# Row tiles of attention, cross attention and experts pipelined against each other

**Profile.** The page is one execution under the profiler, slowest core; times in us unless marked ns, Lnnn a source line. Parts: engine busy times, 40 slices in busy tenths (PEclk is TensorE's granted clock), DMA queues, the critical chain, the costliest instruction groups (busy, mean ns, idle before and its releaser), DMA issues.

```text
span 163.6 us, 2976 instructions; the slowest of 8 cores (159.6 to 163.6 us)
## 1 busy us (share of the span) xinstructions
PE 140.1 (86%) x1149; PEld 91.7 (56%) x1149; DVE 83.5 (51%) x273; ACT 69.6 (43%) x131; POOL 37.3 (23%) x57
## 2 busy tenths in 40 slices
PE   0599989699968868989999996998878999999980
PEld 0236446687723424725555543554454899999970
DVE  0073366688696887237773743335964422121134
ACT  3058585223764837423425254311361485323310
POOL 8405048202730001850244251002002000000002
PEclk9999999999995999999999999999999999999998
DMA  4999999910000000000000000000000000000001
GB/s 116 233 308 318 336 348 317 352 69 4 2 0 0 0 0 0 4 0 0 2 2 4 0 4 0 4 0 0 0 0 0 0 4 2 0 0 4 0 0 32
DMA packets 2656, 10.08 MB, mean 62 GB/s; under 512 B 433, under 2 KB 1105, under 8 KB 2258
## 3 DMA queue, kind: packets, MB, share of 16 engines
q1 hardware_dynamic: 2498, 9.62, 18.6%
q10 hardware_dynamic: 144, 0.26, 0.6%
HBM read 9.75 MB, written 0.13 MB: 60 GB/s over the span
## 4 chain that ended last, share of the span: by engine, by line
PE 67%; DVE 15%; issue 6%; ACT 5%; DMA 3%; POOL 2%; POOLq 0%; DVEq 0%; ACTq 0%
PE bank L1372 10%; PE bank L1354 10%; PE bank L1191 7%; PE bank L952 4%; PE bank L1204 4%; PE bank L947 3%; DMA w_in<-in_w_in 3%; PE bank L1165 3%; PE bank L1237 3%; DVE stats L661 2%; PE bank L981 2%; DVE hid_mem L816 2%; DVE hmax L820 1%; ACT decay_mem L447 1%; PE bank L1329 1%
## 5 line engine op out<-in xcount | busy, mean ns | idle before, releaser
L391 POOL TENSOR_TENSOR rstd<-var,minus_half 128x2 f32<-128x2 f32 (+1 forms) x12 | 7.5, 624 | 86.6 <-DVE var L666 86.4
L849 DVE CUSTOM_DVE_ANT_0 level_mem<-bank,s_pack_sel 128x256 bf16<-128x256 f32 (+1 forms) x32 | 16.5, 555 | 13.7 <-PE bank L1191 13.6
L447 ACT ACTIVATE level_mem<-bank 128x512 f32<-128x512 f32 (+2 forms) x30 | 12.6, 435 | 22.0 <-PE bank L1354 16.9
L947 PE MATMUL bank<-warm 128*128 128x512 bf16 x78 | 20.4, 395 | 0.0
L1372 PEld LDWEIGHTS bank<-experts,level_mem 128*128 128x128 f32 x144 | 18.6, 191 | 1.0 <-ACT level_mem L447 0.2
L1372 PE MATMUL bank<-experts,level_mem 128*128 128x128 f32 x144 | 18.9, 276 | 0.0
L1354 PE MATMUL bank<-x5T,experts 128*128 128x256 f32 x72 | 18.5, 382 | 0.0
L1191 PE MATMUL bank<-chan_mem 32*128 32x256 f32 (+1 forms) x64 | 16.3, 521 | 1.0 <-DVE smax L849 1.0
L930 DVE SCALAR_TENSOR_TENSOR hq_mem<-bank,gates,hq_mem 128x128 f32<-128x128 f32 x16 | 5.6, 350 | 18.7 <-PE bank L1372 18.7
L447 ACT ACTIVATE decay_mem<-bank 128x896 f32<-128x896 f32 (+1 forms) x12 | 9.3, 809 | 12.1 <-PE bank L1204 10.1
L1354 PEld LDWEIGHTS bank<-x5T,experts 128*128 128x128 f32 x72 | 12.4, 191 | 1.5 <-ACT x5T L447 0.5
(11 more groups left out here) (244 smaller groups left out, 251.5 us busy)
## 6 DMA issues: line engine op xcount, KB each, us to landing
experts<-in_w SPq DMA_DIRECT2D x3, 1536.0 KB, 21.6
s_pack_ffn<-in_pack_ffn SPq DMA_DIRECT2D x1, 768.0 KB, 10.9
s_pack_cross<-in_pack_cross SPq DMA_DIRECT2D x1, 748.0 KB, 13.1
s_pack_lev<-in_pack_lev SPq DMA_DIRECT2D x1, 576.0 KB, 8.6
s_pack_mem<-in_pack_mem SPq DMA_DIRECT2D x1, 560.0 KB, 12.0
s_pack_att<-in_pack_att SPq DMA_DIRECT2D x1, 512.5 KB, 14.2
s_pack_out<-in_pack_out SPq DMA_DIRECT2D x1, 448.0 KB, 9.6
s_pack_bc<-in_pack_bc SPq DMA_DIRECT2D x1, 320.0 KB, 6.7
```

The source lines that it names most:

```text
L391: pool.tensor_tensor(rstd[:, k - 1, tt], var[:, k - 1, tt], minus_half[:, tt], ALU.pow).then_inc(rstd_ready[k - 1], 1)
L447: return nc.scalar.activation(out_, in_, func, **kw)
L849: V.tensor_tensor_reduce(out=masked_scores[:, p % 4, 0:keys], in0=place_bank(p)[:, 0:keys], in1=tri_q[:, T - keys:], scale=1.0, scalar=NEG ...
L947: mmul(bank[free][:], warm[:, 0:P], warm[:], start=True, stop=True)
```

**Timings so far.**

| what | before |
|---|---|
| device time, median of 3 runs | 165.64 us (164.66 to 165.94) |
| the profiled execution: its time | 165.39 us |
| the profiled execution: span of its slowest core | 163.6 us |
| PE busy | 140.1 us (86%), 1149 matmuls |
| DVE busy | 83.5 us (51%), 273 instructions |
| ACT busy | 69.6 us (43%), 131 instructions |
| POOL busy | 37.3 us (23%), 57 instructions |

**Computes.**

```python
# x: (4, 512, 128); 16 heads of 8; 8 experts of width 512, top 2, and one shared expert
k, q, v = (proj(W) for W in (W_key, W_query, W_value))
scores = jnp.einsum('bhqd,bhkd->bhqk', q, k) * hd ** (-0.5)
scores = jnp.where(causal, scores, -jnp.inf)
out = jnp.einsum('bhqk,bhkd->bhqd', softmax(scores), v)   # self attention
x = layernorm(x + out @ W_proj.T * c ** (-0.5))
scores = jnp.einsum('bhqd,bhkd->bhqk', Q, K) / np.sqrt(DK)   # cross: Q of x, K and V of 32 context rows
x = layernorm(x + softmax(scores) @ V @ wo.T + bo)
shared = silu(x @ shared_w1.T) @ shared_w2.T
h = jnp.einsum('td,ehd->teh', x, experts_w1)
expert_out = jnp.einsum('teh,edh->ted', silu(h), experts_w2)
x = layernorm(x + shared + jnp.einsum('ted,te->td', expert_out, gates))
```

**Patch.** Every step of the second layer is issued by row tile. The scores of tile 0 go first, for all four quads, then those of tile 1. Tile 0's projection, norm and cross attention stand between the score steps of tile 1, in one ring of three PSUM banks that all of these steps take in turn. Tile 0's nine experts stand between tile 1's projection, norm and cross attention, and tile 1's nine experts come last. One `expand` is now four matmuls of 128 moving columns for one tile; the turned scores and the weighing of values are split by tile as well, from 16 matmuls for a quad to 8 for tile 0 and 16 for tile 1. The keys, queries and values of the second half are projected between the score steps. All diagonals are cleared by GpSimd. The router's exponent goes from ScalarE to GpSimd (a power of e), and ScalarE loads the table of Exp and that of Silu once more among the experts. All `keep_warm` calls from the attention's end to the experts are gone.

```diff
-    places = []
-    for g in range(QUADS):
-        for u in range(NU):
-            for i in range(GROUPS):
-                places.append(("s", g, u, i))
-                if g >= 1 and u == 0 and i == 1:
-                    places.append(("m", g - 1, 0, 0))
-    places.append(("m", QUADS - 1, 0, 0))
+
+    steps = [(g, u) for u in range(NU) for g in range(QUADS)]
+    between = {
+        0: [[], [], [], [("K", 0)]],
+        1: [[], [], [], [("Q", 0)]],
+        2: [[], [], [], [("K", 1)]],
+        3: [[], [], [], [("Q", 1), ("V", 0)]],
+        4: [[], [], [], [("pvT", 0)]],
+        5: [[("attT", 0)], [("x4", 0)], [], [("x4T", 0)]],
+        6: [[("cs", 0)], [], [], [("pT", 0)]],
+    }
+    places = [("s", 0, 0, i) for i in range(GROUPS)]
+    for n in range(STEPS - 1):
+        more, (g, u) = between[n], steps[n + 1]
+        places += [("s", g, u, 0), *more[0], ("s", g, u, 1), ("m", *steps[n]), *more[1],
+                   ("s", g, u, 2), *more[2], ("s", g, u, 3), *more[3]]
+    places += [("m", QUADS - 1, 1), ("co", 0), ("coT", 0), ("x5", 0), ("pvT", 1), ("x5T", 0), ("attT", 1), ("gate", 0)]
+    places += [(kind, 1) for kind in ("x4", "x4T", "cs", "pT", "co", "coT", "x5", "x5T", "gate")]
     return places
...
+            def mask_diagonals(n):
+                pairs_ = (slice(0, GROUPS),) if n < QUADS else (slice(0, 2), slice(2, 4))
+                for k, heads in enumerate(pairs_):
+                    pool.wait_ge(exp_done, exps_by(n) - len(pairs_) + k + 1)
+                    bits = diagonals(n, heads).bitcast(I32)
+                    pool.tensor_tensor(bits, bits, live[:, None, None].broadcast_to([P, heads.stop - heads.start, 2, OWN]),
+                                       ALU.mult).then_inc(live_pool, 1)
+
+            def gate_powers(u):
+                pool.wait_ge(gsub_ready, u + 1)
+                pool.tensor_tensor(gexp[:, u], euler[:], glog[:, u], ALU.pow).then_inc(gexp_ready, 1)
+
+            for n in range(5):
+                mask_diagonals(n)
+            rstd_of(4, 0, slice(0, 1))
+            for n in range(5, STEPS):
+                mask_diagonals(n)
+            rstd_of(5, 0, slice(0, 1))
+            pool.wait_ge(euler_set, 1)
+            gate_powers(0)
+            rstd_of(4, 1, slice(1, 2))
+            rstd_of(5, 1, slice(1, 2))
+            gate_powers(1)
+            rstd_of(6, 0, slice(0, 1))
+            rstd_of(6, 1, slice(1, 2))
...
+            def hidden(x):
+                act.wait_ge(h_ps, x + 1)
+                if x >= 3:
+                    act.wait_ge(e_ps, x - 2)
+                do(act_h[:, x % 3], tiles(bank[4 + x % 3][:]), ACT.Silu).then_inc(h_act, 1)
...
+            exponents(0)
+            copy_keys(0)
+            exponents(1)
+            copy_queries(0)
+            exponents(2)
+            copy_keys(1)
+            exponents(3)
+            copy_queries(1)
+            spread_values(source("V", 0)[:, 0:Q], 1).then_inc(copied, 1)
+            copy_weighed(0)
+            exponents(4)
+            copy_turned("attT", 0, attT)
+            act.wait_ge(drained, drained_by("x4", 0))
+            do(x4raw[:], source("x4", 0)[:, 0:P], ACT.Copy).then_inc(copied, 1)
+            exponents(5)
+            copy_turned("x4T", 0, x4T)
+            cross_exponents(0)
+            exponents(6)
+            copy_cross_weights(0)
+            exponents(7)
+            copy_turned("coT", 0, catt)
             act.preload_act_table(ACT.Silu)
...
-            for n in range(2 * SLICES):
-                e, half = divmod(n, 2)
-                if n == 4:
-
-                    act.wait_ge(gsub_ready, 1)
-                    do(gexp[:], glog[:], ACT.Exp).then_inc(gexp_ready, 1)
-                    act.preload_act_table(ACT.Silu)
-                act.wait_ge(h_ps, n + 1)
-                if e >= 2:
-                    act.wait_ge(e_ps, NU * (e - 1))
-                do(act_h[:, e % 2, 2 * half:2 * half + 2], tiles(bank[(0, 1, 6, 7)[n % 4]], Q),
-                   ACT.Silu).then_inc(h_act, 1)
+            copy_weighed(1)
+            copy_turned("x5T", 0, x5T)
+            hidden(0)
+            copy_turned("attT", 1, attT)
+            hidden(1)
+            hidden(2)
+            copy_turned("x4T", 1, x4T)
+            hidden(3)
+            hidden(4)
+            act.preload_act_table(ACT.Exp)
+            cross_exponents(1)
+            act.preload_act_table(ACT.Silu)
+            copy_cross_weights(1)
+            hidden(5)
+            hidden(6)
+            hidden(7)
+            copy_turned("coT", 1, catt)
+            hidden(8)
+            copy_turned("x5T", 1, x5T)
+            for x in range(9, UNITS):
+                hidden(x)
...
+            row_maxima(1, 1, 0)
+            row_maxima(1, 1, 1)
+            with_maxima(0, 1)
+            row_maxima(1, 1, 2)
+            row_maxima(1, 1, 3)
+            share_of_sums(0)
+            row_maxima(2, 1, 0)
+            row_maxima(2, 1, 1)
+            with_maxima(1, 1)
+            V.bn_stats(stats[:, 3, 0], source("x4", 0)[:, 0:P]).then_inc(drained, 1)
+            dve.wait_ge(drained, drained_by("x4", 0))
+            chain(V.bn_aggr(mv[:, 3, 0], stats[:, 3, 0]))
+            V.tensor_scalar(var[:, 3, 0:1], mv[:, 3, 0:1, 1], EPS * D * D, None, ALU.add).then_inc(var_ready[3], 1)
+            row_maxima(2, 1, 2)
+            dve.wait_ge(copied, copied_by("x4", 0))
+            norm_apply(4, 0, (0,), lambda t: x4raw[:], x4)
+            row_maxima(2, 1, 3)
+            row_maxima(3, 1, 0)
+            cross_scores(0)
+            row_maxima(3, 1, 1)
+            with_maxima(2, 1)
+            cross_maxima(0)
+            row_maxima(3, 1, 2)
+            row_maxima(3, 1, 3)
+            with_maxima(3, 1)
+            cross_sums(0)
+            cross_scaled(0)
+
+            def held(kind, u):
+                here = source(kind, u)
+                return lambda t: here[:, 0:P]
+
+            norm_stats(5, (0,), held("x5", 0))
+            norm_apply(5, 0, (0,), held("x5", 0), x5, drained)
+            share_of_sums(1)
+            gate_logits(0)
+            norm_stats(4, (1,), held("x4", 1), EPS * D * D)
+            gate_ranks(0)
+            norm_apply(4, 1, (1,), held("x4", 1), x4, drained)
+            add_expert(0)
+            gate_shares(0)
+            add_expert(1)
+            cross_scores(1)
+            add_expert(2)
...
+                for t in range(2 * u + 2):
+                    first = max(u * P, t * OWN)
+                    for i in range(GROUPS):
+                        last = mmul(bank[4 + i][:, t * P:t * P + (u + 1) * P - first],
+                                    kT[group(i, GROUP), g // 2, t * P:(t + 1) * P],
+                                    q2[group(i, GROUP), g, first:(u + 1) * P], start=True, stop=True)
+                last.then_inc(st_ps, 1)
...
+                order = ((0, 1), (1, 0))[s] if u == 0 else ((0, 1, 2, 3), (1, 2, 3, 0))[s]
+                for t in order:
+                    if t >= 2 * u:
+                        pe.wait_ge(live_pool, exps_by(n))
+                    first = max(u * P, t * OWN)
+                    width = (u + 1) * P - first
+                    for j in range(GROUPS):
+                        last = mmul(bank[3][32 * j:32 * j + 32, base + P - width:base + P], vpad[:, t, 4 * g + j],
+                                    prob[:, n % 2, j, t * P:t * P + width], start=s == 0 and t == 0, stop=s == 1 and t == 0)
+                last.then_inc(pv_done, 1)
...
+            def expand(x):
+                u, e_ = divmod(x, SLICES)
+                if x == 0:
+                    pe.wait_ge(experts_loaded, 16 * 3)
+                    pe.wait_ge(exp_done, exps_by(STEPS - 1))
+                if e_ == 0:
+                    pe.wait_ge(copied, copied_by("x5T", u))
+                if x >= 3:
+                    pe.wait_ge(h_act, x - 2)
+                for c in range(FC):
+                    last = mmul(bank[4 + x % 3][:, c * P:(c + 1) * P], experts[:, e_, c * P:(c + 1) * P],
+                                x5T[:, u * P:(u + 1) * P], start=True, stop=True)
+                last.then_inc(h_ps, 1)
+
+            def contract(x):
+                e_ = x % SLICES
+                pe.wait_ge(h_act, x + 1)
+                if x >= 2:
+                    pe.wait_ge(e_added, x - 1)
+                for c in range(FC):
+                    last = mmul(bank[(3, 7)[x % 2]][:, 0:P], act_h[:, x % 3, c],
+                                experts[:, e_, FF + c * P:FF + (c + 1) * P], start=c == 0, stop=c == FC - 1)
+                last.then_inc(e_ps, 1)
...
+            pe.wait_ge(copied, copied_by("Q", 1))
+            fill(2, 1, 0)
+            turn_attention(0)
+            fill(2, 1, 1)
+            maxima(1, 1, 1)
+            add_attention(0)
+            fill(2, 1, 2)
+            turned(5)
+            fill(2, 1, 3)
+            weigh(4)
+            turn_x4(0)
+
+            fill(3, 1, 0)
             pe.wait_ge(kv_blk, 2)
...
-            def expand(n):
```

(177 more changed lines are left out.)

534 lines of the change are left out of this document (228 added, 306 removed).

**Effect.** New time over old: 1.062, so slower.

| | time, median (lowest to highest) | ratio, 95% interval |
|---|---|---|
| before | 165.23 us (164.66 to 165.94) | |
| after | 175.47 us (174.58 to 175.92) | 1.062 (1.053 to 1.070) |

The kernel became 6.2% slower. First the page of the kernel after: the span, the busy share of TensorE and its granted clock in 40 slices.

A forecast was written before the change was run, and what follows sets the result against it. TensorE was taken to bound all three stages, partly with unread matmuls and waits. Terms of -9.35, about -1, +2.4, +0.4 and +3 us, together -4.5 us, took 165.6 to about 161.1 us, range 156.5 to 166.2.

The forecast's parts named there:

- TensorE bounds all three stages, but not with useful work: Self attention's end to first expert: TensorE busy 16.95 of 20.1 us, 6.2 us of it unread matmuls; 9.35 us can be filled.
- The chains hidden: Between self attention and first expert: the other tile's work fills TensorE while it waits for other engines' chain, -9.35 us.
- the idle time in self attention: Within self attention: about -1 us of the 1.94 us in which TensorE is idle.
- Small matmuls (+2.4 us): Turned scores and weighing: 64 more small matmuls at 0.04 us each, +2.4 us.
- expand (+0.4 us): 72 more expand matmuls, +0.4 us.
- Stalls (+3 us): VectorE in self attention's second half, tile 0's serial chain before its first expert, and two further ScalarE table loads: +3 us.
- The strongest way to the other side: Ring delays tile 1's four steps 1.5 us each, tile 0's chain exposed 5 us: 167.5 us; slower by over 1% had 0.13.

**Why the prediction was wrong.**

The prediction was 161.1 us (156.5 to 166.2), with a 0.73 chance of faster; the kernel took 175.5 us against 165.2 us. The main cause is TensorE's granted clock: in tile 1's score steps it falls to half, 1.2 GHz, at 93 to 97 us and stays there until 117 to 125 us. Cores that lost it had a median span of 170.8 us, the few that kept it 160.1 us. Two things that the change did to these steps bring the fall about: it sets most of the small score matmuls (32 of 128 rows) one by one between matmuls of full height, and it leaves at most one unread matmul in a step, where the kernel before has two to four for each quad of heads. With the score matmuls put back into adjacent pairs and four unread matmuls at each of tile 1's maxima, and nothing else changed, the clock stayed at full on all 32 cores of four executions and the kernel took 161.2 us. Each alone was not enough: the four unread matmuls kept the clock on 24 of 32 cores (176.5 us), the pairs alone on 53 of 80 (167.4 us), and the kernel after has 5 of 32.

Point by point:

- **What bounds the kernel.** "TensorE bounds all three stages, but not with useful work" was right. The step that failed is what the sum made of it: TensorE's work was reordered and its unread matmuls taken out, and the granted clock was not a term. The rows said 1.00 for the clock in each stage; that this would stay so with other matmuls was assumed in silence, and cost 10.7 us (170.8 against 160.1). With 14 unread matmuls taken out of the self attention of the kernel before, the clock was lost on 24 of 32 cores and the time rose to 170.7 us. The 25 unread matmuls between self attention and experts, which the forecast counted as 6.2 us to be filled, were not taken out alone in any run.
- **The chains hidden and the idle time in self attention (-9.35 and -1 us).** Right in kind, and in size as a total. From the first score matmul to the first expert the kernel before, core 3, needs 57.0 us, and from there to the end 37.2 us:

```profile
69.40:126.40 57.00, 51.27 (x452) 27.71 (x450) 32.48 (x104) 20.56 (x37) 13.31 (x19) 1.00 0.00 1
126.40:163.60 37.20, 32.55 (x220) 30.28 (x220) 10.47 (x41) 13.42 (x21) 1.09 (x2) 0.98 0.02 5
```

  and a core at full clock with two unread matmuls at each of tile 1's maxima, 49.0 and 44.1 us:

```profile
65.70:114.70 49.00, 47.21 (x527) 26.50 (x526) 25.93 (x91) 18.09 (x36) 15.16 (x17) 1.00 0.01 2
114.70:158.80 44.10, 38.51 (x322) 36.48 (x322) 17.81 (x67) 15.28 (x26) 5.42 (x6) 1.00 0.01 4
```

  Counted from the first score matmul, tile 0's experts start 8.0 us sooner, and the second stretch grows by 6.9 us, since tile 1's projection, norm and cross attention now stand in it. Net 1.1 us, on cores without clock loss. TensorE's idle time over both stretches fell from 10.4 to 7.4 us and its unread matmuls from 11.9 to 4.8 us, together 10.1 us. But the busy time of the other matmuls rose by 9.0 us, where the sum had 2.8 us for more matmuls and 3 us for stalls.
- **Small matmuls (+2.4 us) and expand (+0.4 us).** The first was mis-sized and in the wrong place. Its price, 0.04 us, is that of a record, and 64 float32 matmuls are 128 records, so its own working gives 4.8 us. At full clock the turned scores and the weighing are busy for 6.6 + 3.3 + 5.3 + 2.4 = 17.6 us against 11.0 + 7.4 = 18.4 us before, so the 64 more matmuls cost nothing. The cost was in matmuls that the sum took as unchanged: the 512-key scores, 15.6 instead of 10.6 us, as most of them no longer run in pairs. These 5.0 us are where most of the gain at full clock went: with the pairs restored they took 11.4 us, and the median span at full clock fell from 160.1 to 156.8 us, 4.6 us under that of the kernel before. `expand` cost 0.7 us. The remaining 3 to 4 us of the 9.0 are spread over many small groups, and no run separates them.
- **Stalls (+3 us).** VectorE's row maxima and the table loads were named. In the first of the two stretches of the core at full clock, which holds all score steps, TensorE sat idle for 1.8 of 49.0 us, where the kernel before had 1.9 of 23.8 us idle within self attention alone: no new stalls show. With tile 1's exponent turned into a copy and its two table loads left out, in a kernel with 25 more unread matmuls, cores at full clock moved by 0.3 us. The loads are not even more than before, seven in either kernel: two of them stood around the router's exponent, which has moved to GpSimd.
- **The strongest way to the other side** was the ring of three banks, with 167.5 us. The side was right, the mechanism was not: the ring still has three banks in the runs with 156.8 and 158.2 us at full clock.

The forecast number, 161.1 us, is that of the change with its order repaired and 13 more unread matmuls (161.2 us), and the 4.5 us of gain forecast are close to the 4.6 us of the cores at full clock with pairs. Both agreements are chance: the terms for the small matmuls and for the stalls did not come, and the change as made has two costs that the sum did not hold, 5.0 us of score matmuls no longer side by side and 10.7 us of half clock.

What stays open: why lone score matmuls make the clock fall. Besides using 32 of TensorE's 128 rows, they come with transposes between them, and no run tells the two apart. In the run that put unread matmuls between single scores, 22 of 32 cores lost the clock in spite of 25 more of them than in the kernel after, so the number of unread matmuls alone does not decide. The counts of cores come from different chips: 24 of 32 was measured on one, 53 of 80 and 32 of 32 on another, and the 5 of 32 in a run of its own. The busy times of the score matmuls don't hang on that: they are the same to 0.1 us on every traced core of a kernel that kept its clock.

**What to carry to other kernels.**

When TensorE's work is reordered, look at which matmuls become neighbours: two that use different strips of 32 rows cost here what one costs (1.08 and 1.07 us), and a matmul of full height between them doubles the price of the pair, while the mean duration of one record hardly moves (620 to 633 ns). The sign in a profile is a busy time that rises towards count times mean: here from 10.6 to 15.6 us, where 32 records of 0.62 to 0.63 us add up to some 20. Unread matmuls are not waste before it is shown that the clock stays up without them; take them out, or thin them, as a change of its own. And look at every core's clock and span: here 7 of 8 cores of one execution had spans of 160.6 to 164.0 us, and a single one at half clock, 174.9 us, set the time.

**What the runs showed of the hardware.**

- In the kernel after, the granted clock fell to half on a TensorE that had been busy for 11.73 of the 12 us before, and stayed there for 24 to 31 us although TensorE was busy for 27.55 of the next 28 us.
- Whether a core falls differs between cores and executions of the same program: 5 of 32 held in the kernel after, 24 of 32 with sixteen unread matmuls in tile 1's score steps instead of three, and the same core does so in one execution and not in the next (core 1 of the kernel after: mean clock 0.916, then 0.984).
- A lone score matmul of 32 rows and 512 float32 columns takes 1.07 to 1.12 us, a pair on two strips 1.08 to 1.13 us (1.42 us where the second started later). The 16 of tile 1 are busy for 10.6 us in the kernel before, for 15.6 us with most of them alone, and for 17.8 us with a 128x512 matmul set ahead of ten of them.
